# Streaming the gate and up weights of a gated expert layer slice by slice, with finished sums copied out by ScalarE

### What does this kernel compute?

```python
g = jnp.einsum('bsd,edf->ebsf', h, Wg)
u = jnp.einsum('bsd,edf->ebsf', h, Wu)
expert_outs = jnp.einsum('ebsf,efd->ebsd', jax.nn.silu(g) * u, Wd)
expert_output = jnp.einsum('be,ebsd->bsd', gating_probs, expert_outs)
shared = jnp.einsum('bsf,fd->bsd', jax.nn.silu(h @ Sg) * (h @ Su), Sd)
x = x + (1.0 - sg) * expert_output + sg * shared
```

### What does the change do?

Gate and up weights get four slots (`gu_w`, both halves of a slice in one transfer); the slice of unit n+3 is loaded once unit n-1 is done, in every unit. The first expert's slices are stored to DRAM from the slots first. Down weights of an expert stay in `dn_w` and are loaded once an expert. `w_scratch` holds two experts. From the fifth group on, the four sums of a finished group are copied from PSUM to `work` by ScalarE (`copy_sums`), and VectorE scales and adds them from SBUF over four units (`closing_steps`). From the third expert on, a ninth preparation task an expert rounds, splits, stores and loads sums of down blocks (`ds_w`); the code that would use them, and the down path with seven products, is gated by `seven`, which is never true as `FIRST, END = NG, NG`. `u2` and the operands of the down products change their buffers.

```diff
+    FIRST, END = NG, NG
+    def seven(m):
+        return FIRST <= m // NF < END and m % NF < 2
-        w_hi = sb("w_hi", [P, NF, NOPER * P], F32R)
-        w_lo = sb("w_lo", [P, NF, NOPER * P], F32R)
+        gu_w = sb("gu_w", [P, 4, 2, NGU * P], F32R)
+        dn_w = sb("dn_w", [P, NF, 2, 2 * P], F32R)
+        ds_w = sb("ds_w", [P, 2, 4 * P], F32R)
...
-        PREP_STEPS = ((0, 1, 2), (3, 4, 5), (6, 7, 8), (8, 9, 10), (11, 12, 13), (14, 15, 16), (16, 17, 18), (19, 20, 21))
+        PREP_FIRST = ((0, 1, 2), (3, 4, 5), (6, 7, 8), (8, 9, 10), (11, 12, 13), (14, 15, 16), (16, 17, 18), (19, 20, 21))
+        PREP_LATER = (0, 4, 6, 8, 12, 14, 16, 20, 22)
...
+        def closing_steps(g):
+            return {2: ("scale", 0), 3: ("add", 0), 4: ("scale", 1), 5: ("add", 1)} if g == NG - 1 else \
+                   {4: ("scale", 0), 5: ("add", 0), 6: ("scale", 1), 7: ("add", 1)}
+        COPIED = NP - 1
...
-            def load_slot(k):
-                e, s = divmod(k, NF)
-                n = (e * NP - 1) * NF + s
-                sp.wait_ge(p_done[3], n + 1)
-                sp.wait_ge(d_done[0], n + 1)
-                sp.wait_ge(d_done[1], n + 1)
-                sp.wait_ge(split_hi_stored, 16 * (k - NF + 1))
-                sp.dma_start(w_hi[:, s].bitcast(F32), w_scratch[s, 0]).then_inc(slot_landed[s], 16)
-                sp.wait_ge(split_lo_stored, 16 * (k - NF + 1))
-                sp.dma_start(w_lo[:, s].bitcast(F32), w_scratch[s, 1]).then_inc(slot_landed[s], 16)
+            def store_gu(s):
+                sp.wait_ge(wlo_raws, s + 1)
+                sp.wait_ge(wlo_dve, s + 1)
+                sp.dma_start(w_scratch[s, :, :, :NGU * P], gu_w[:, s % 4].bitcast(F32)).then_inc(gu_stored[s % 4], 16)
+            def load_gu(n):
+                e, s = n // NF // NP, n % NF
+                sp.wait_ge(p_done[3], n - 3)
+                if e == 0:
+                    sp.wait_ge(gu_stored[n % 4], 16 * (NF // 4))
+                else:
+                    sp.wait_ge(split_hi_stored, 16 * (task_of(e, s) - NF + 1))
+                    sp.wait_ge(split_lo_stored, 16 * (task_of(e, s) - NF + 1))
+                sp.dma_start(gu_w[:, n % 4].bitcast(F32),
+                             w_scratch[e % 2 * NF + s, :, :, :NGU * P]).then_inc(gu_landed[n % 4], 16)
+            def load_dn(e, s):
...
+                sp.dma_start(dn_w[:, s].bitcast(F32), w_scratch[e % 2 * NF + s, :, :, NGU * P:]).then_inc(dn_landed[s], 16)
...
                 if 1 <= g < NP and f == 2:
                     store_x(g)
+                if n < NF:
+                    store_gu(n)
+                if NF <= n + 3 < NU:
+                    load_gu(n + 3)
                 if ("hi", n - 1) in prepared:
-                    store_split_hi(prepared["hi", n - 1])
+                    store_split(0, prepared["hi", n - 1])
...
                 if f == 1 and NP <= g + 1 < NG:
                     load_x(g + 1)
...
             def product(bank, a, b, n, first):
-                s, x = n % NF, n // NF % 2
+                s, x = n % 4, n // NF % 2
...
+                nc.tensor.matmul(out, gu_w[:, s, 0, c], xop[:, x, b, 0], start=first, stop=False, skip_group_check=True)
...
-                    elif g % NP == 0:
-                        pe.wait_ge(slot_landed[f], 32 * e)
+                else:
+                    pe.wait_ge(gu_landed[n % 4], 16 * ((n - NF) // 4 + 1))
...
+            def copy_sums(t, c):
+                act.wait_ge(d_done[t], plain((c + 1) * NF))
+                act.wait_ge(acc_done[t], c)
+                nc.scalar.copy(work[:, t].rearrange("p k n -> p (k n)"),
+                               down_ps[:, t].rearrange("p k n -> p (k n)")).then_inc(closed[t], 1)
...
+            def scale_sums(t, c):
...
+                nc.vector.tensor_tensor(a, a, x, ALU.mult).then_inc(sum_scaled[t], 1)
+            def accumulate_sums(t, c):
...
+                nc.vector.tensor_tensor(acc, acc, work[:, t].rearrange("p k n -> p (k n)"),
+                                        ALU.add).then_inc(acc_done[t], 1)
...
             def lo_raws_first(k):
                 dve.wait_ge(whi_done, 2 * k + 1)
-                minus(w_lo[:, k, RAWS], stage[:, k % 2, RAWS], w_hi[:, k, RAWS].bitcast(F32), wlo_raws)
+                minus(gu_w[:, k % 4, 1, 4 * P:], stage[:, k % 2, GU], gu_w[:, k % 4, 0, 4 * P:].bitcast(F32), wlo_raws)
+                dve.wait_ge(dhi_first, k + 1)
+                minus(dn_w[:, k, 1], stage[:, k % 2, DN], dn_w[:, k, 0].bitcast(F32), dlo_first)
```

More of the change, by code:

```diff
@@ L35 @@
 BX, BY, BZ, BV = range(4)
-S1, S2, S3, S4, A11, A12, A22, D1, D2, A21 = range(10)
+S1, S2, S3, S4, A11, A12, A22, D1, D2 = range(9)
 NOPER = 9
+NGU = 7
 NRAW = 6
@@ L42, with moe_program @@
 NX = 7
-def moe_program(nc, x_dram, gating_dram, shared_dram, w_dram, out_dram):
+HB11, HT1, HB21, HB22, HT3, HT2, HT4 = range(7)
+DOWN = {1: (HB11, None, (0, D1)), 2: (HB21, None, (1, D1)), 3: (HB22, S4, None), 4: (HT4, None, (1, D2)),
+        5: (HT1, S1, None), 6: (HT2, S2, None), 7: (HT3, S3, None)}
+def moe_program(nc, x_dram, gating_dram, shared_dram, w_dram, d_dram, out_dram):
     NT, _, K, _ = x_dram.shape
@@ L93, in moe_program @@
         raw_landed = [sem(f"raw_landed{i}") for i in range(2)]
-        slot_landed = [sem(f"slot_landed{s}") for s in range(NF)]
+        gu_stored = [sem(f"gu_stored{s}") for s in range(4)]
+        gu_landed = [sem(f"gu_landed{s}") for s in range(4)]
+        dn_landed = [sem(f"dn_landed{s}") for s in range(NF)]
+        ds_landed = sem("ds_landed")
         x_landed = [sem(f"x_landed{i}") for i in range(2)]
@@ L126, in moe_program @@
         h_done = [sem(f"h_done{t}") for t in range(2)]
+        d_done = [sem(f"d_done{t}") for t in range(2)]
         hhi_done = [sem(f"hhi_done{t}") for t in range(2)]
         hlo_done = [sem(f"hlo_done{t}") for t in range(2)]
+        q_done = {p: sem(f"q{p}_done") for p in range(1, 8)}
+        ohi_done = [sem(f"ohi_done{o}") for o in range(7)]
+        olo_done = [sem(f"olo_done{o}") for o in range(7)]
+        hsum_done = {o: sem(f"hsum_done{o}") for o in (HT1, HT3, HT2, HT4)}
+        p1_taken = sem("p1_taken")
+        p15_added = sem("p15_added")
+        p156_taken = sem("p156_taken")
+        total_done = sem("total_done")
+        p5_taken = sem("p5_taken")
+        total_copied = sem("total_copied")
+        closed = [sem(f"closed{t}") for t in range(2)]
+        sum_scaled = [sem(f"sum_scaled{t}") for t in range(2)]
         scaled_done = [sem(f"scaled_done{t}") for t in range(2)]
@@ L140, in moe_program, with task, task_of @@
         RAWS = slice(4 * P, NOPER * P)
+        STAGED = slice(5 * P, 10 * P)
+        GU = slice(5 * P, 8 * P)
+        DN = slice(8 * P, 10 * P)
         def lo_dve(k):
             return k + 1 if k < NF else NF + 2 * (k - NF + 1)
+        def task(k):
+            if k < 2 * NF:
+                return divmod(k, NF)
+            e, i = divmod(k - 2 * NF, NF + 1)
+            return e + 2, i - 1
+        def task_of(e, s):
+            return e * NF + s if e < 2 else 2 * NF + (e - 2) * (NF + 1) + s + 1
+        NK = task_of(NE, -1)
         TOKENS = {B11: (0, 0), B21: (0, 1), B22: (1, 1)}
@@ L154, in whole @@
             if o in SUM_ORDER:
-                return work[:, 0 if g == 0 and o == T4 else 2 + SUM_ORDER.index(o) % 2]
+                return hsum[:, 0 if g == 0 and o == T4 else 1 + SUM_ORDER.index(o) % 2]
             if g < 2:
@@ L179, in lo_count @@
             return NX * g + order.index(o) + 1
-        PREP_STEPS = ((0, 1, 2), (3, 4, 5), (6, 7, 8), (8, 9, 10), (11, 12, 13), (14, 15, 16), (16, 17, 18), (19, 20, 21))
+        PREP_FIRST = ((0, 1, 2), (3, 4, 5), (6, 7, 8), (8, 9, 10), (11, 12, 13), (14, 15, 16), (16, 17, 18), (19, 20, 21))
+        PREP_LATER = (0, 4, 6, 8, 12, 14, 16, 20, 22)
         def prep_units(k):
-            e, s = divmod(k, NF)
-            return [(e - 1) * NP * NF + NF + r for r in PREP_STEPS[s]]
+            e, s = task(k)
+            base = (e - 1) * NP * NF + NF
+            if e == 1:
+                return [base + r for r in PREP_FIRST[s]]
+            r = base + PREP_LATER[s + 1]
+            return [r, r, r + 1]
         prepared = {}
-        for k in range(NF, NE * NF):
+        for k in range(NF, NK):
             for what, n in zip(("sum", "hi", "lo"), prep_units(k)):
@@ L196, in moe_program, with made_of @@
         raw_loads = {}
-        for k in range(NF, NE * NF):
+        for k in range(NF, NK):
             n = NF - 1 + k - NF if k < NF + 2 else prep_units(k - 2)[2] + 1
             raw_loads.setdefault(n, []).append(k)
+        def closing_steps(g):
+            return {2: ("scale", 0), 3: ("add", 0), 4: ("scale", 1), 5: ("add", 1)} if g == NG - 1 else \
+                   {4: ("scale", 0), 5: ("add", 0), 6: ("scale", 1), 7: ("add", 1)}
+        COPIED = NP - 1
+        def made_of(o):
+            if o in hsum_done:
+                return hsum[:, {HT1: 0, HT3: 1, HT2: 2, HT4: 0}[o]]
```

(309 more changed lines are left out.)

194 lines of the change are left out of this document (102 added, 92 removed).

### What did one profiled run look like?

How to read it: one execution, slowest core, us unless ns; L and a number is a source line. 1 busy time by engine, 2 the same in 40 slices (tenths; PEclk the granted TensorE clock), 3 DMA queues, 4 the chain that set the end, 5 groups by cost and what they waited for, 6 DMA issues and landing times.

```text
span 2178.1 us, 27766 instructions
## 1 busy us (share of the span) xinstructions
PE 2167.4 (100%) x9528; PEld 1790.1 (82%) x9528; DVE 1450.9 (67%) x2373; ACT 1185.4 (54%) x2190; POOL 0.2 (0%) x4
## 2 busy tenths in 40 slices
PE   9999999999999999999999999999999999999999
PEld 7888888888888888888888888888888888888887
DVE  8887657666667666665676567665666566765557
ACT  6656555554555555555555555555555555545454
POOL 0000000000000000000000000000000000000000
PEclk9999999999999999999999999999999999999999
DMA  5444932574355724484356634483257435572200
GB/s 215 170 185 159 372 127 108 193 291 172 147 193 185 295 91 166 151 297 164 139 193 235 239 132 173 160 316 127 100 193 291 172 147 192 194 281 89 97 30 39
DMA packets 65789, 393.21 MB, mean 181 GB/s; under 512 B 7472, under 2 KB 7472, under 8 KB 52784
## 3 DMA queue, kind: packets, MB, share of 16 engines
q1 hardware_dynamic: 65504, 390.92, 48.0%
q10 hardware_dynamic: 144, 0.52, 0.1%
HBM read 263.49 MB, written 130.02 MB: 181 GB/s over the span
## 4 chain that ended last, share of the span: by engine, by line
PE 96%; DMA 1%; DVE 1%; ACT 1%; issue 0%; DVEq 0%; ACTq 0%
PE gu_ps L328 20%; PE gu_ps L330 20%; PE gu_ps L329 20%; PE down_ps L337 12%; PE down_ps L339 12%; PE down_ps L338 12%; DMA w_scratch<-split 1%; ACT xop L437 0%; DMA stage<-w 0%; DVE w_lo L508 0%; ACT gu_ps L467 0%; ACT h L501 0%; DVE h_lo L508 0%; DVE u L584 0%; DVE h L626 0%
## 5 line engine op out<-in xcount | busy, mean ns | idle before, releaser
L328 PE MATMUL gu_ps<-xop,w_hi 128*128 128x512 f32 x2016 | 786.9, 390 | 4.2 <-ACT gu_ps L467 1.6
L329 PE MATMUL gu_ps<-xop,w_lo 128*128 128x512 f32 x2016 | 785.4, 390 | 0.0
L330 PE MATMUL gu_ps<-xop,w_hi 128*128 128x512 f32 x2016 | 785.4, 390 | 0.0
L612 DVE TENSOR_TENSOR u<-p_sb,gu_ps 128x512 f32<-128x512 f32 x288 | 198.1, 688 | 646.2 <-PE gu_ps L330 645.5
L501 ACT ACTIVATE h<-gu_ps 128x512 f32<-128x512 f32 x288 | 172.3, 598 | 539.9 <-PE gu_ps L330 539.9
L328 PEld LDWEIGHTS gu_ps<-xop,w_hi 128*128 128x128 f32 x2016 | 378.6, 188 | 88.3 <-ACT gu_ps L467 4.5
L337 PE MATMUL down_ps<-h_hi,w_hi 128*128 128x512 f32 x1152 | 449.0, 390 | 1.4 <-DVE work L595 0.7
L339 PE MATMUL down_ps<-h_lo,w_hi 128*128 128x512 f32 x1152 | 448.8, 390 | 0.0
L338 PE MATMUL down_ps<-h_hi,w_lo 128*128 128x512 f32 x1152 | 448.8, 390 | 0.0
L330 PEld LDWEIGHTS gu_ps<-xop,w_hi 128*128 128x128 f32 x2016 | 378.6, 188 | 78.4
L329 PEld LDWEIGHTS gu_ps<-xop,w_lo 128*128 128x128 f32 x2016 | 378.7, 188 | 77.5
(11 more groups left out here) (34 smaller groups left out, 528.5 us busy)
## 6 DMA issues: line engine op xcount, KB each, us to landing
xop<-x_scratch SPq DMA_DIRECT2D x32, 3584.0 KB, 14.0
w_scratch<-split SPq DMA_DIRECT2D x128, 576.0 KB, 4.6
w_hi<-w_scratch SPq DMA_DIRECT2D x64, 576.0 KB, 6.9
w_lo<-w_scratch SPq DMA_DIRECT2D x64, 576.0 KB, 8.6
acc_scratch<-out_acc SPq DMA_DIRECT2D x32, 1024.0 KB, 6.6
out_acc<-acc_scratch SPq DMA_DIRECT2D x32, 1024.0 KB
stage<-w SPq DMA_DIRECT2D x72, 384.0 KB, 3.6
x_scratch<-xop SPq DMA_DIRECT2D x4, 3584.0 KB, 13.6
```

The costliest lines, as they stand in the source:

```text
L328: nc.tensor.matmul(out, w_hi[:, s, c], xop[:, x, b, 0], start=first, stop=False, skip_group_check=True)
L329: nc.tensor.matmul(out, w_lo[:, s, c], xop[:, x, b, 0], start=False, stop=False, skip_group_check=True)
L330: return nc.tensor.matmul(out, w_hi[:, s, c], xop[:, x, b, 1], start=False, stop=True, skip_group_check=True)
L612: nc.vector.tensor_tensor(u2[:, n % 2], p7_sb[:], gu_ps[:, BY, :], ALU.add).then_inc(u2_done, 1)
```

### How long did it take before?

| | before |
|---|---|
| median time | 2179.39 us (2179.24 to 2179.42) |
| profiled execution, time / span | 2179.86 us / 2178.1 us |
| TensorE busy | 2167.4 us, 100% |
| VectorE busy | 1450.9 us, 67% |
| ScalarE busy | 1185.4 us, 54% |
| granted TensorE clock | 1.00 |
| DMA | 393.21 MB, 181 GB/s, first queue 48% of the 16 engines |
| chain that ended last | TensorE 96%, DMA 1%, VectorE 1%, ScalarE 1% |

### Faster or slower?

The kernel needs nearly the same time, 0.17% more.

The kernel with the change takes 2182.86 us (median of 20, 2181.76 to 2185.38) where the kernel before takes 2179.44 (2179.22 to 2180.24): ratio 1.0017, 95% interval 1.0010 to 1.0024, 3.4 us slower. Spans of the profiled executions: 2178.1 us before, 2181.5 us after.

What follows compares the result with a forecast made beforehand. The prediction took TensorE to bound the kernel, so only its idle gaps could change. It summed the crowded fourth group, the start and the vanished end wait to 2179.4 + 3 = 2182.4 us, range 2178.5 to 2190.

Steps and rivals of the forecast that it cites:

- the steady state would not notice the streaming: Steady pace: the same 33 matmuls a unit, slices asked for about 22 us ahead land in time, so nothing to win.
- The forecast total of 600 MB: Whole span: 257 MB of gate and up slices plus down loads and extra stores, estimated 600 MB at 275 GB/s.
- one or two slices in the crowded queue: Fourth group: slices of 0.92 MB put into the queue with operand load, operand store and split store, 2.6 to 5.2 us once.
- the forecast 350 GB/s: Fourth group's burst: transfer rate, from 8.9 MB in 25 us, used to turn one or two slices into time.
- The mechanism: Fourth group: a later split store, with ScalarE's next rounding starting only at 228.89, delays TensorE by nearly the whole 2.6 to 5.2 us.
- Half a microsecond for the start: Start of the kernel: extra operations there cost perhaps 0.5 us.
- The wait of 0.7 us near the end: Near the end: one 0.7 us wait for the sums goes away.
- ScalarE's copies of the sums would fit into its idle time: Group ends: ScalarE's copies, 1 us each, twice a group, fit into its idle time.
- The forecast bad case: Slices late after every operand load: 1 us in each of 32 groups makes 2211 us; no separate chance given.

### Why was the prediction right?

Forecast: 2182.4 us in a range of 2178.5 to 2190, with a chance of 0.58 for the same time as before and 0.38 for a longer one. Measured: 2182.86 us, 3.4 us longer (ratio 1.0017).

The main cause of the outcome is one stall of TensorE near 230 us, 4.7 us in the trace against 0.5 before. In the fourth group the load and the store of whole operands (3584 KB each) stand in the transfer queue; the change puts one slice of 896 KB ahead of them and one behind. Behind all four stands the split store, which takes rounded weights of the next expert to DRAM so that ScalarE can round the next ones. With the operand store alone moved four units later, the kernel takes 2178.52 us, and the stall is gone; with the operand traffic left and only those two slices cut to a seventh, it takes 2179.40. The same move of the store leaves the kernel before at 2179.18 us, no different. So the store and the slices cost only together.

- That the steady state would not notice the streaming: right. Between 240 and 2100 us the trace before holds 8208 matmuls at 184 GB/s and the one after 8207 at 281 GB/s. A slice lands 8.4 us after it is asked for (median), of 22 us that it may take. The forecast total of 600 MB came out as 608.
- That one or two slices in the crowded queue would cost 2.6 to 5.2 us once: right, with the stall growing by 4.2 us; the sum had used about 3.2. At the forecast 350 GB/s both slices make 5.2 us; in the trace they set the rounding back by 4.45, which is 0.41 MB a us. Both counted: without their 1.57 MB the rounding started 4.1 us sooner. The reason is that SyncE, held up by earlier waits, asked for the first of them only at 202.57 us, right ahead of the operand load at 203.83.
- The mechanism was named half. The prediction had TensorE wait only through ScalarE's rounding, which waits for the split store. In the trace TensorE first waits 2.59 us for the second slice itself, asked for at 206.91 us and there only at 231.9, 25 us later, and then 1.54 us for ScalarE. With slice and split store exchanged in the queue TensorE waited 3.76 us for the slice, and the kernel took 2184.83 us, part of it by a lower clock behind that gap: it is the amount of data ahead, not one of the two transfers. The Trainium skill, in "DMA: Bandwidth & Descriptors", "Queues, rings and completion order", says that each DMA engine takes the descriptors of a ring in order; the traces agree, with the rounding behind the split store 4.45 us later for the 1.83 MB put ahead of it.
- Half a microsecond for the start: the trace shows 0.28. The wait of 0.7 us near the end goes away: right, and it was worth 0.99, since a restart costs about 0.27 us beyond the idle time. These two errors cancel half of that of the stall: 3.2 + 0.5 - 0.7 was forecast, 4.2 + 0.3 - 1.0 came. That the total is off by only 0.5 us is in part luck.
- That ScalarE's copies of the sums would fit into its idle time: right, and they do more than the prediction gave them. With the streaming kept and the sums scaled from PSUM by VectorE as before, the kernel takes 2186.10 us: the end wait comes back, and VectorE, which has two splits of the weight preparation right behind the scaling, is late at 21 group ends, 2.3 us in all.
- The forecast bad case, slices late behind every operand load at 2211 us, did not come: no wait of TensorE stands in the trace after between 260 and 2090 us.

### What carries over to other kernels?

With TensorE busy all the time, half again the traffic cost nothing here until one burst held up a transfer that somebody needed: look for the places where the trace of before already shows a transfer ending with no time to spare, and add up the bytes that the change puts ahead of it. A transfer that nobody waits for (here the store of operands, for which only a load in the next group waits) is then moved out of the burst; that was one condition in the code and worth 4.3 us, more than the whole loss. And work moved to another engine is judged beside the rest of the change: by the timelines the copies by ScalarE paid mostly because the new preparation order had filled the place behind the scaling on VectorE.

### What did the runs show of the hardware?

A stall can cost more than its idle time. In the run with slice and split store exchanged, TensorE idled 3.76 us, and the granted clock stood at half, the 1.2 GHz level, from about 234 to 237 us; the matmul distances in that stretch went from 0.227 to 0.43 us, and 1.6 us of the 5.6 lost there came from this. In the profiled execution of the change, with two gaps of 2.59 and 1.54 us, the clock stayed at full speed; with the sums scaled from PSUM by VectorE, where the first gap was only 1.80 us, it stood at 0.50 from 232 to 235 us. Other executions of the change, of which there is no trace, show a mean clock of 0.998 and took 2184.7 to 2185.4 us, where those at 1.000 took 2181.8 to 2183.4. Without the stall, with the operand store moved, eleven executions lie within 0.35 us. The Trainium skill, in "TensorE: Matmul & The Clock Gate", Part 1, says that the clock is set by how busy the array was recently; these rows agree, and they show that the length of a gap alone does not decide it: one of 1.80 us was followed by the lower clock, one of 2.59 us was not.

Transfers at 0.97 of the DMA engines' time and 362 GB/s left the pace of the matmuls as it was: 90 in the 20 us from 220 to 240 us with the store moved, at the same 0.227 us from start to start as in quiet stretches.
